# A four-layer graph network on one core: transposed adjacency as a second input, packed weights, neighbour scans placed elsewhere

## Chip, cores and metric

One NeuronCore of a Trainium2 chip runs the whole program. The metric is the device time of one execution in microseconds. Engines are called PE (TensorE, matrix products), DVE (VectorE), ACT (ScalarE), POOL (GpSimd) and SP (SyncE, whose queue issues the loads).

## What is computed

x is 1354 x 128, adj 1354 x 1354 with some five non-zero entries a row, the diagonal among them, all in fp32. Four pre-norm residual layers follow each other:

```
h = relu(layernorm(x)); x = x + L0(h, adj)   # 3 rounds: v = mlp(adj@u); u = mlp(adj@v); returns v
h = relu(layernorm(x)); x = x + L1(h, adj)   # degree-normalised aggregation, tanh/artanh maps, W
h = relu(layernorm(x)); x = x + L2(h, adj)   # laplacian, 4 nearest neighbours by distance, laplacian again
h = relu(layernorm(x)); x = x + L3(h, adj)   # 4 attention heads over the non-zero neighbours
```

mlp is three 128 x 128 products, each with bias and leaky ReLU. Only the last v is returned, so layer 0 is five aggregations with an MLP each.

## The kernel before

Rows are padded to 11 tiles of 128 (NT = 11, NP = 1408). A holds the adjacency by rows, A[:, t, :] is tile t; AT holds its transpose. In an aggregation AT is the streamed operand, since PE contracts over partitions. X is the residual, H the normalised rows, U the rows of the running round (U and H lie in the tile UH), R holds Z, T1 and T2, the MLP's activations by columns. Columns go in three chunks of 4, 4 and 3 tiles (512, 512, 384 columns), each with a PSUM bank of its own.

**Order of work.** Each engine has one program, written out by hand, and executes it in order; semaphores join them. Nothing is scheduled for the author.

**Loads.** SP issues x, tiles 0 to 3 of adj, 13 small transfers of early weights, the other 7 tiles, then 10 transfers of later weights (lines 501 to 527). All 23 weight transfers count on one semaphore, ld_w.

**Opening (stage 0).** DVE computes the layer norm (line 422 to 451), with squares on ACT and the root on POOL. Meanwhile PE transposes adj tile by tile (line 1325, 11 blocks a tile) and ACT copies each group out of PSUM into AT (line 564). Tiles 0 to 3 make chunk 0 complete, then come its 22 aggregation matmuls (line 300; an fp32 product runs as two instructions), tiles 4 to 7, the MLP of chunk 0 and so on:

```python
            for t in range(4, 8):
                transpose_tile(t)
            pe.wait_ge(ld_w, 16 * N_WEIGHTS)
            pe_l1(pe, 0, 0, 0)
```

**Stages 1 to 4.** Aggregation of a stage and the MLP of the last one are interleaved on PE (pe_stage, line 361). The MLP of a chunk goes PE product (310, 318, 325), ACT bias (339), DVE leaky ReLU (346), and DVE makes the new U (352, 357). PE and ACT run these in a hardware loop of two iterations with two stages each; DVE has them written out. Between dve_rest, which ends stage s − 1, and dve_stage, DVE scans one tile for its neighbours:

```python
            for s in range(1, LAST_STAGE + 1):
                dve_rest(dve, s - 1, (s - 1) % 2)
                dve_neighbours(link, EARLY + s - 1, SCR)
                dve_stage(dve, s, s % 2)
```

**Neighbour scan.** dve_neighbours (line 479) finds the up to 16 largest entries of a row and their columns in five passes over 1354 elements: max, max_index, match_replace, max, max_index (lines 480 to 484). The results, WG and IG, are first read in layer 2, in the plan of lines 912 to 926, which decides how layer 3 gathers. Before, tiles 0 to 2 are scanned ahead of the first MLP, 3 to 5 inside it, 6 to 9 in stages 1 to 4, tile 10 in layer 1 behind row 1. ACT in its idle times sums each row (573, 596) and counts its non-zeros (489, 491).

**Layers 1 and 2.** PE aggregates row tile by row tile (line 1374, 22 matmuls each; the tile of t − 2 is transposed at line 1363 between). In layer 1 DVE divides each row as it comes (834 to 838). In layer 2 ACT takes the rows; then follow z, its leaky ReLU on DVE (930), the distances (1442, 1443), and the four nearest per row (961).

## Time and profile before

| what | us |
|---|---|
| three runs | 653.29, 675.82, 680.27; median 675.82 |
| profiled execution, span | 654.1 (no other time is given with it) |
| PE busy | 550.8 (84%) |
| DVE busy | 432.7 (66%) |
| ACT busy | 283.7 (43%) |
| POOL busy | 194.5 (30%) |

The span is the time from the first to the last instruction of one profiled execution; a row of the timeline has start, busy time, engine, line, operation, written tile <- read tiles, shape and count, and in brackets the idle time before it with what ended it. PEclk is the granted clock of PE as a share of 2.4 GHz.

### The profile page before, as it was taken

To read this page: it belongs to the slowest core of one execution; us is meant where nothing else is said; L and a number is where in the kernel's file an instruction comes from. 1 tells how busy PE (TensorE), PEld (TensorE's weight loads), DVE (VectorE), ACT (ScalarE), POOL (GpSimd) and SP (SyncE) were. 2 spreads that over 40 slices of the span, in tenths; PEclk is the share of its full clock that TensorE was granted. 3 is DMA by queue.
4 is the path that set the end of the run, shared out by engine and by line. 5 is a ranking of instruction groups with operands and counts; after the bars stand their busy time and mean duration, and the time that the engine had idled before them with its cause. 6 is when DMAs were issued, how large, how long until landed. Compare 5 with 4: busy or idle time off the path is not lost.

```text
span 654.1 us, 7548 instructions
## 1 busy us (share of the span) xinstructions
PE 550.8 (84%) x2247; PEld 334.1 (51%) x2247; DVE 432.7 (66%) x1545; ACT 283.7 (43%) x820; POOL 194.5 (30%) x185
## 2 busy tenths in 40 slices
PE   4959899999997489149999979858958799999996
PEld 3526445455544489049633369854523354545443
DVE  7959753535353875680248973565389899999972
ACT  5324534434352425421400010121448688887882
POOL 3000000000000401210002347740488778777500
PEclk9979999999999599669959967867979899999999
DMA  7720000000000000000000011103335445544200
GB/s 250 300 76 0 1 0 1 0 0 0 0 0 0 2 0 1 1 1 1 2 0 1 17 37 50 52 25 122 125 97 138 133 120 139 157 128 110 60 6 11
DMA packets 21068, 35.35 MB, mean 54 GB/s; under 512 B 5681, under 2 KB 13509, under 8 KB 21028
## 3 DMA queue, kind: packets, MB, share of 16 engines
q0 software_dynamic: 8736, 19.65, 11.2%
q1 hardware_dynamic: 12292, 15.24, 6.7%
q8 instruction: 17, 0.28, 0.2%
q14 instruction: 23, 0.19, 0.1%
HBM read 44.01 MB, written 5.04 MB: 75 GB/s over the span
## 4 chain that ended last, share of the span: by engine, by line
PE 49%; DVE 24%; ACT 8%; POOL 6%; issue 5%; SPq 5%; DMA 2%; POOLq 0%; DVEq 0%
PE PS L300 17%; PE PS L1374 8%; DVE UH L1104 7%; PE PS L1442 6%; ACT A L734 5%; DVE UH L1124 4%; POOL XG L1282 4%; PE PS L1443 2%; PE PS L325 2%; PE PS L1505 2%; PE PS L310 2%; PE PS L318 2%; SPq L523 1%; PE PS L1511 1%; PE PS L1575 1%
## 5 line engine op out<-in xcount | busy, mean ns | idle before, releaser
L300 PE MATMUL PS<-AT,UH 128*128 128x512 f32 (+1 forms) x330 | 137.1, 559 | 0.9 <-ACT AT L564 0.9
L1312 POOL DMA_INDIRECT A<-tab,IGU x96 | 118.9, 1238 | 54.1 <-issue 52.3
L734 ACT ACTIVATE A<-A,EW 128x128 f32<-128x128 f32 x384 | 116.6, 388 | 25.9 <-DVE EW L1068 25.9
L1575 PE MATMUL PS<-A,ident 128*128 128x512 f32 x192 | 94.1, 616 | 9.1 <-ACT A L734 8.1
L300 PEld LDWEIGHTS PS<-AT,UH 128*128 128x128 f32 x330 | 62.1, 191 | 63.5 <-issue 50.3
L1374 PE MATMUL PS<-XG,AT 128*128 128x129 f32 (+1 forms) x484 | 62.7, 293 | 32.2 <-DVE XG L905 22.9
L1374 PEld LDWEIGHTS PS<-XG,AT 128*128 128x128 f32 x484 | 61.7, 209 | 32.6 <-issue 23.0
L1104 DVE SCALAR_TENSOR_TENSOR UH<-UH,aB 128x128 f32<-128x128 f32 x320 | 70.3, 288 | 0.0
L1251 POOL TENSOR_TENSOR st<-st,mhalf 128x11 f32<-128x11 f32 (+2 forms) x5 | 7.7, 1543 | 200.1 <-DVE st L796 199.0
L1575 PEld LDWEIGHTS PS<-A,ident 128*128 128x128 f32 x192 | 34.3, 193 | 61.2 <-ACT A L734 36.0
L346 DVE SCALAR_TENSOR_TENSOR R<-R 128x512 f32<-128x512 f32 (+1 forms) x30 | 19.2, 647 | 60.1 <-ACT R L339 60.1
L339 ACT ACTIVATE R<-PS,bcol 128x512 f32<-128x512 f32 (+1 forms) x30 | 19.5, 652 | 61.0 <-PE PS L318 39.2
L1124 DVE TENSOR_TENSOR UH<-A,AT 128x1536 f32<-128x1536 f32 (+1 forms) x22 | 42.8, 1946 | 0.1
L1453 PE MATMUL PS<-UH,AT 128*128 128x128 f32 x242 | 35.2, 312 | 4.6 <-DVE I L962 3.4
L1442 PE MATMUL PS<-R 128*128 128x512 f32 (+1 forms) x66 | 38.7, 672 | 0.0
L1282 POOL DMA_INDIRECT XG<-tab,I x33 | 33.4, 1011 | 12.7 <-issue 9.4
L1453 PEld LDWEIGHTS PS<-UH,AT 128*128 128x128 f32 x242 | 34.3, 228 | 5.1 <-DVE I L962 3.6
L1251 POOL TENSOR_TENSOR S<-S,phalf 128x4 f32<-128x4 f32 x11 | 11.1, 1007 | 82.6 <-DVE S L964 82.6
L961 DVE MAX8 V<-PS 128x8 f32<-128x1354 f32 x11 | 17.3, 1576 | 16.1 <-PE PS L1443 16.1
L1325 PE MATMUL PS<-ident,A 128*128 128x128 f32 x121 | 18.6, 317 | 9.6 <-DMA A<-in_adj 7.9
L1104 DVE DVE_READ_ACCUMULATOR UH<-UH,aB 128x1 f32 x320 | 26.1, 82 | 0.0
L333 ACT ACTIVATE R<-PS 128x512 f32<-128x512 f32 (+1 forms) x15 | 8.4, 560 | 40.1 <-PE PS L300 34.4
(251 smaller groups left out, 860.7 us busy)
## 6 DMA issues: line engine op xcount, KB each, us to landing
A<-in_adj SPq DMA_DIRECT2D x10, 677.0 KB, 8.8
tab<-AT SPq DMA_DIRECT2D x11, 322.0 KB, 2.8
A<-tab,IGU POOLq DMA_INDIRECT x96, 3.6
X<-in_x SPq DMA_DIRECT2D x1, 640.0 KB
out<-X SPq DMA_DIRECT2D x10, 64.0 KB
XG<-tab,I POOLq DMA_INDIRECT x33, 2.5
GW<-in_L_gnn_w SPq DMA_DIRECT2D x2, 256.0 KB, 10.9
tab<-UH SPq DMA_DIRECT2D x2, 256.0 KB, 2.3
```

The lines of the kernel that those rows point to most:

```text
L300: last = nc.tensor.matmul(bank(3 * kind + c, hi - lo), src[:, j, :], AT[:, j, lo:hi], start=(j == 0), stop=(j == NT - 1))
L339: nc.scalar.activation(dst[:, lo:hi], bank(5 + layer, hi - lo), ACT.Identity, bias=bcol[:, 2 * kind + layer - 1:2 * kind + layer]).then_in ...
L346: nc.vector.scalar_tensor_tensor(dst[:, lo:hi], dst[:, lo:hi], 0.01, dst[:, lo:hi], ALU.mult, ALU.max).then_inc(said, 1)
L734: ins = nc.scalar.activation(EG[:, k % NE, h * D:(h + 1) * D], GB[u % NG][:, k, HD:HD + D], ACT.Copy, scale=EW[:, T, g * GS + k, h:h + 1])
L1104: ins = nc.vector.scalar_tensor_tensor(TT[:, k, h * D:(h + 1) * D], src[:, k - a, h * D:(h + 1) * D], 0.0, aB[:, h * D:(h + 1) * D], ALU.m ...
L1124: rest = link.mark(nc.vector.tensor_tensor(TT[:, n:GS, :], G[:, n:GS, 0:HD], x1.unsqueeze(1).to_broadcast([P, GS - n, HD]), ALU.add))
L1282: pool.indirect_dma_start(G2[:, t % NEAR, k - 1, :], None, TAB2[:, :], bass.IndirectOffsetOnAxis(ap=I8[:, t, k:k + 1], axis=0))\
L1312: pool.indirect_dma_start(GB[u % NG][:, k, :], None, TAB3[:, :], bass.IndirectOffsetOnAxis(ap=IGU[:, T, at:at + 1], axis=0), bounds_check= ...
L1374: last = nc.tensor.matmul(bank(t % 6, n), AT[:, j, t * P:(t + 1) * P], src[:, j, 0:n], start=(j == 0), stop=(j == NT - 1))
L1442: nc.tensor.matmul(b, Z[:, t * P:(t + 1) * P], T1[:, lo:hi], start=True, stop=False)
L1453: ins = nc.tensor.matmul(bank(3 + t % 3, D), AT[:, j, t * P:(t + 1) * P], U[:, j, :], start=(j == 0), stop=(j == NT - 1))
L1575: nc.tensor.matmul(bank(b), ident[:, :], EG[:, k % NE, :], start=(g == 0 and k == 0), stop=(T == NT and g == 1 and k == GS - 1)).then_inc( ...
```

## The change

The host hands over five arrays in place of 26: x padded and laid out by partition, adj padded, adjT (its transpose, cut into three column chunks and laid out by partition), the early weights as one array of 1029 columns, the late ones as one of 3200. SP issues x, then adjT in nine pieces (three column chunks of three tile groups each, a semaphore a piece) with the early weights behind the first, then the 11 tiles of adj, then the late weights. Transposes, their evictions and the fills of padding are gone. The scans: none in stage 0, two in each of stages 1 to 4 (tiles 0 to 7), none in layer 1, and tiles 8 to 10 in layer 2 ahead of the plan. Row sums on ACT go three a stage (two in stage 4). The loops over stages are written out on PE and ACT.

```diff
+            sp.dma_start(X[:, :, :].rearrange("p t d -> p (t d)"), x).then_inc(ld_x, 16)
+            for c in range(NC):
+                lo, hi = cols(c)
+                for g, (a, b) in enumerate(GROUPS):
+                    n = hi - lo
+                    sp.dma_start(AT[:, a:b, lo:hi],
+                                 adjT[:, NT * lo + a * n:NT * lo + b * n].rearrange("p (j i) -> p j i", i=n))\
+                      .then_inc(ld_at[c][g], 16)
+                    if c == 0 and g == 0:
+                        sp.dma_start(WE[:, :], early).then_inc(ld_w, 16)
+            for t in range(NT):
+                sp.dma_start(A[:, t, :], adj[t * P:(t + 1) * P, :]).then_inc(ld_a[t], 16)
+            sp.dma_start(WR[:, :], late).then_inc(ld_r, 16)
...
+                if src is H and j in (0, 4, 8):
+
+                    pe.wait_ge(ld_at[c][j // 4], 16)
+                    if c == 0:
+                        pe.wait_ge(h_ready, j // 4 + 1)
...
             for s in range(1, LAST_STAGE + 1):
                 dve_rest(dve, s - 1, (s - 1) % 2)
-                dve_neighbours(link, EARLY + s - 1, SCR)
+                for t in (2 * s - 2, 2 * s - 1):
+                    dve.wait_ge(ld_a[t], 16)
+                    dve_neighbours(link, t, SCR)
                 dve_stage(dve, s, s % 2)
...
-                if t == 1:
-                    dve_neighbours(link, NT - 1, SCR)
...
+            for t in range(2 * LAST_STAGE, NT):
+                dve_neighbours(link, t, SCR)
             link(nc.vector.tensor_scalar(c16[:, :, :], WG[:, :, :], 0.0, None, ALU.is_gt))
...
             pe_agg(pe, 0, 0, 0, 0, NT, H)
-            for t in range(4, 8):
-                transpose_tile(t)
-            pe.wait_ge(ld_w, 16 * N_WEIGHTS)
+            pe.wait_ge(ld_w, 16)
+            pe_agg(pe, 0, 0, 1, 0, 5, H)
             pe_l1(pe, 0, 0, 0)
```

PE at the start of its program, before (here an fp32 product is one row):

```order
L1325 MATMUL PS<-ident,A 128x128 x44
L300 MATMUL PS<-AT,UH 128x512 x11
L1325 MATMUL PS<-ident,A 128x128 x44
L310 MATMUL PS<-R,W 128x512
L300 MATMUL PS<-AT,UH 128x512 x5
L318 MATMUL PS<-R,W 128x512
L300 MATMUL PS<-AT,UH 128x512 x3
L1325 MATMUL PS<-ident,A 128x128 x33
```

and in the changed kernel, where line 308 is the aggregation and lines 318, 326 and 333 the MLP's products:

```order
L308 MATMUL PS<-AT,UH 128x512 x16
L318 MATMUL PS<-R,WE 128x512
L308 MATMUL PS<-AT,UH 128x512 x3
L326 MATMUL PS<-R,WE 128x512
L308 MATMUL PS<-AT,UH 128x512 x3
L333 MATMUL PS<-WE,R 128x128 x4
L308 MATMUL PS<-AT,UH 128x384 x5
```

The transposes are gone from between the aggregations, and five matmuls of chunk 1 now stand ahead of the first MLP product.

DVE in the changed kernel, from the last new U of one stage to the first leaky ReLUs of the next (lines 488 to 492 are the scan, 354 the leaky ReLU):

```order
L365 SCALAR_TENSOR_TENSOR UH<-XG 128x384
L488 MAX WG<-A 128x8
L489 MAX_INDEX IG<-WG,A 128x8
L490 MATCH_REPLACE XG<-WG,A 128x1354
L491 MAX WG<-XG 128x8
L492 MAX_INDEX IG<-WG,XG 128x8
L488 MAX WG<-A 128x8
L489 MAX_INDEX IG<-WG,A 128x8
L490 MATCH_REPLACE XG<-WG,A 128x1354
L491 MAX WG<-XG 128x8
L492 MAX_INDEX IG<-WG,XG 128x8
L354 SCALAR_TENSOR_TENSOR R<-R 128x512 x2
```

and before:

```order
L357 SCALAR_TENSOR_TENSOR UH<-XG 128x384
L480 MAX WG<-A 128x8
L481 MAX_INDEX IG<-WG,A 128x8
L482 MATCH_REPLACE XG<-WG,A 128x1354
L483 MAX WG<-XG 128x8
L484 MAX_INDEX IG<-WG,XG 128x8
L346 SCALAR_TENSOR_TENSOR R<-R 128x512 x2
```

Five rows of one more tile have come in ahead of the leaky ReLUs.

## Rows read from the trace of the kernel before

**Rows 1.** Head of the page

```profile
span 654.1 us, 7548 instructions
```

**Rows 2.** PE in order of time, stages 0 to 3: start us, us, engine line op

```profile
7.91 2.58 PE L1325 MATMUL PS<-ident,A 128*128 128x128 f32 x11 [7.91 <-DMA A<-in_adj]
...
19.28 9.68 PE L300 MATMUL PS<-AT,UH 128*128 128x512 f32 x22 [0.89 <-ACT AT L564]
28.80 5.58 PE L1325 MATMUL PS<-ident,A 128*128 128x128 f32 x44
41.56 2.05 PE L310 MATMUL PS<-R,W 128*128 128x512 f32 x2 [7.18 <-ACT R L333]
...
73.78 1.16 PE L325 MATMUL PS<-W,R 128*128 128x128 f32 x8 [2.39 <-DVE R L346]
...
79.53 13.05 PE L300 MATMUL PS<-AT,UH 128*128 128x512 f32 x32
...
102.97 1.02 PE L300 MATMUL PS<-AT,UH 128*128 128x512 f32 x2
...
113.59 13.05 PE L300 MATMUL PS<-AT,UH 128*128 128x512 f32 x32
...
129.91 1.02 PE L318 MATMUL PS<-R,W 128*128 128x512 f32 x2
...
138.70 1.12 PE L318 MATMUL PS<-R,W 128*128 128x512 f32 x2 [0.65 <-DVE R L346]
...
147.66 13.05 PE L300 MATMUL PS<-AT,UH 128*128 128x512 f32 x32
```

**Rows 3.** Windows from the start: busy us of PE, PEld, DVE, ACT, POOL, PEclk, DMA share, GB/s

```profile
8.00:10.00 2.00, 2.00 (x10) 2.00 (x11) 1.86 (x7) 1.75 (x12) 0.67 (x1) 1.00 1.03 428
...
22.00:24.00 2.00, 2.00 (x6) 0.88 (x5) 1.97 (x3) 0.00 (x0) 0.00 (x0) 1.00 1.02 422
...
10.00:20.00 10.00, 7.54 (x38) 6.70 (x37) 9.60 (x22) 7.58 (x22) 4.74 (x15) 1.00 0.83 285
```

**Rows 4.** DVE in order of time, start and stage 2

```profile
5.94 0.69 DVE L422 TENSOR_REDUCE st<-X 128x4 f32<-128x512 f32 x1 [2.72 <-DMA X<-in_x]
...
10.51 0.87 DVE L451 TENSOR_SCALAR UH<-XG,st 128x128 f32<-128x128 f32 x4
...
114.87 1.56 DVE L480 MAX8 WG<-A 128x8 f32<-128x1354 f32 x1
...
121.49 1.56 DVE L484 FIND_INDEX8 IG<-WG,XG 128x8 uint32<-128x1354 f32 x1
128.32 0.69 DVE L346 SCALAR_TENSOR_TENSOR R<-R 128x512 f32<-128x512 f32 x1 [5.27 <-ACT R L339]
```

**Rows 5.** ACT in order of time, stage 2

```profile
111.03 1.37 ACT L596 ACTIVATE JUNK<-A 128x1408 f32 x1
...
124.10 0.60 ACT L333 ACTIVATE R<-PS 128x512 f32<-128x512 f32 x1 [3.79 <-PE PS L300]
```

**Rows 6.** PE in order of time, layer 1

```profile
223.29 10.38 PE L1374 MATMUL PS<-XG,AT 128*128 128x129 f32 x66 [9.31 <-DVE XG L812]
...
236.18 2.62 PE L1374 MATMUL PS<-XG,AT 128*128 128x129 f32 x22
241.68 0.33 PE L1363 MATMUL PS<-ident,UH 128*128 128x128 f32 x1 [2.88 <-DVE UH L838]
241.85 4.26 PE L1374 MATMUL PS<-XG,AT 128*128 128x129 f32 x22
```

**Rows 7.** DVE in order of time, layer 2

```profile
289.09 0.24 DVE L912 TENSOR_SCALAR c<-WG 128x176 f32<-128x176 f32 x1
...
293.47 0.20 DVE L926 CAST IGU<-away 128x88 uint32<-128x88 f32 x1
318.81 0.69 DVE L930 SCALAR_TENSOR_TENSOR R<-R 128x512 f32<-128x512 f32 x1 [25.14 <-ACT R L670]
```

**Rows 8.** Window of the distance matmuls, layer 2

```profile
334.00:336.00 2.00, 2.00 (x4) 0.78 (x3) 1.87 (x4) 0.00 (x0) 0.02 (x1) 0.50 0.00 0
```

More of the change, by code:

```diff
@@ L45 @@
 FAR = 1 << 20
-EARLY = 6
 SLOPE = 0.01
@@ L115, in cols, with build @@
     return CHUNKS[c][0] * P, CHUNKS[c][1] * P
-def build(nc, x, adj, v_unused, uW1, ub1, uW2, ub2, uW3, ub3, vW1, vb1, vW2, vb2, vW3, vb3,
-          hW, hb, lW1, lb1, lW2, lb2, gw1, gw2, ga, gWlin, gw, out):
+def build(nc, x, adj, adjT, early, late, out):
     with ExitStack() as ctx:
@@ L496, in _ @@
         def _(sp):
-            def rows(t):
-                return P if t < NT - 1 else LAST
-            full = NT - 1
-            sp.dma_start(X[:, 0:full, :], x[0:full * P, :].rearrange("(t p) d -> p t d", p=P)).then_inc(ld_x, 16)
-            sp.wait_ge(pads, 2)
-            sp.dma_start(X[0:LAST, full, :], x[full * P:N, :]).then_inc(ld_x, 16)
-            def load_tiles(a, b):
-                for t in range(a, b):
-                    sp.dma_start(A[0:rows(t), t, 0:N], adj[t * P:t * P + rows(t), :]).then_inc(ld_a[t], 16)
@@ L574, in rowsum @@
                                      accum_out=st[:, ROWSUM, t:t + 1]).then_inc(rowsum_ready, 1)
-            for t in range(0, 4):
-                transposed(t)
-            for t in range(4, 8):
-                transposed(t)
-            act.wait_ge(ld_w, 16 * N_WEIGHTS)
+            act.wait_ge(ld_w, 16)
             act_agg(act, 0, 0, 0)
@@ L583, in _ @@
             act_bias(act, 0, 0, 0, 2)
[L584 to L585 removed]
             act_agg(act, 0, 0, 1)
             act_bias(act, 0, 0, 1, 1)
[L588 to L589 removed]
             act_agg(act, 0, 0, 2)
[L592 to L608 removed]
+            for s in range(1, LAST_STAGE + 1):
+                act_rest(act, s - 1, (s - 1) % 2)
+                for t in range(3 * (s - 1), min(3 * s, NT)):
+                    rowsum(t)
+                act.wait_ge(rowsum_ready, min(3 * s, NT))
+                act_count(act, 2 * (s - 1))
+                act_count(act, 2 * (s - 1) + 1)
+                act_stage(act, s, s % 2)
             act_rest(act, LAST_STAGE, 0)
+            act.wait_ge(ld_r, 16)
             def squares(dst, src, ready, base, said):
@@ L1351, in _ @@
             pe_agg(pe, 0, 0, 2, 5, NT, H)
-            with pe.Fori(0, ROUNDS - 1) as r:
-                pe_stage(pe, 2 * r + 1, 1)
-                pe_stage(pe, 2 * r + 2, 0)
+            for s in range(1, LAST_STAGE + 1):
+                pe_stage(pe, s, s % 2)
             pe_rest(pe, LAST_STAGE, 0)
@@ L1617, with rows, heads @@
     from concourse.bass_utils import run_bass_kernel_spmd as _run
+    f = {k: _np.asarray(v) for k, v in inputs.items()}
+    def rows(a):
+        return _np.broadcast_to(a.reshape(1, -1), (P, a.size))
+    def heads(a):
+        return a.transpose(1, 0, 2).reshape(P, HEADS * D)
+    x = _np.zeros((NP, D), _np.float32)
+    x[:N] = f["x"]
+    adj = _np.zeros((NP, NP), _np.float32)
+    adj[:N, :N] = f["adj"]
+    by_col = adj.T.reshape(NT, P, NP).transpose(1, 0, 2)
+    u, v, g = "L0_gnn_uv_", "L0_gnn_vu_", "L3_gnn_"
+    packed = {
+        "x": x.reshape(NT, P, D).transpose(1, 0, 2).reshape(P, NT * D),
+        "adj": adj,
+        "adjT": _np.concatenate([by_col[:, :, cols(c)[0]:cols(c)[1]].reshape(P, -1) for c in range(NC)], 1),
+        "early": _np.concatenate([f[u + "W1"], f[u + "W2"], f[u + "W3"], f[v + "W1"], f[v + "W2"], f[v + "W3"],
+                                  rows(f[u + "b3"]), rows(f[v + "b3"])]
+                                 + [f[k].reshape(P, 1) for k in (u + "b1", u + "b2", v + "b1", v + "b2", "L2_gnn_b1")], 1),
+        "late": _np.concatenate([rows(f["L1_gnn_b"]), rows(f["L2_gnn_b2"]), f["L1_gnn_W"], f["L2_gnn_W1"],
+                                 f["L2_gnn_W2"], heads(f[g + "w1"]), heads(f[g + "w2"]), rows(f[g + "a"]),
+                                 heads(f[g + "Wlin"]), f[g + "w"].reshape(HEADS, P, D).transpose(1, 0, 2).reshape(P, HD)], 1),
+    }
     nc = _bacc.Bacc("TRN2", target_bir_lowering=False, num_devices=1)
     arrays, args = {}, []
-    for name in _INS:
-        a = _np.ascontiguousarray(inputs[name])
+    for name, a in packed.items():
+        a = _np.ascontiguousarray(a)
         arrays[f"in_{name}"] = a
```

119 lines of the change are left out of this document (24 added, 95 removed).

## Prediction

> **What bounds the kernel now.** I read the page's head first (654.1 us of span, [rows 1]), then TensorE (PE) in order of time through layer 0. Layer 0 has one opening stage (stage 0) and four more of one pattern. In [rows 2] the reader is to see three things. First, PE spends the opening on transposing the adjacency and on waiting: 11 transposes from 7.91, the aggregation of column chunk 0 only at 19.28, and a wait of 7.18 us before the first MLP product at 41.56, which needs one early weight but waits for all 23 weight transfers. Second, from the block of 32 aggregation matmuls that starts at 79.53 the pattern repeats: 113.59, 147.66, so 34.07 us a stage. Third, in that pattern PE waits only 0.65 us (138.70). So after the opening PE sets the time of layer 0, and before it the order of loads and transposes does. VectorE (DVE) shows the second resource that matters: one tile's neighbour scan takes 121.49 + 1.56 − 114.87 = 8.2 us [rows 4]. In layer 1 one scan holds PE up, and in layer 2 DVE waits 25.14 us for ScalarE (ACT) [rows 6, 7].
>
> **The opening (gain).** Removed are 121 transposes, their 33 evictions on ACT, three scans ahead of the MLP and three inside it, and the wait for all weights. What is left of stage 0 on PE, in columns streamed: chunk 0 and 1 are 44 matmul instructions of 512 (11 tiles, two passes each, as the x22 of 19.28 shows), chunk 2 is 22 of 384, three MLP products of 512 are 6 instructions, and the third product of chunk 0 is 8 of 128. That is 25,600 + 8,448 + 1,024 = 35,072 columns. The block of 32 (24 of 512, 8 of 384: 15,360 columns) takes 13.05 us, 0.85 ns a column; the x22 of 19.28 takes 0.86 [rows 2]. That makes 29.8 to 30.2 us; the small overlap of neighbouring groups brings it to 29.6.
>
> When may it start? It needs H of chunk 0, which DVE had at 10.51 + 0.87 = 11.38, 5.44 us after it found x loaded at 5.94 [rows 4]. Now one transfer brings x, issued first, with no fill before it and no second piece: I put its landing at 4.6 (between 3.5 and 5.9), H of chunk 0 at 10.0 and the first matmul at 10.2.
>
> PE starts slowly. The window at 8 us gives a granted clock of 1.00, which is 2.4 GHz [rows 3], yet the 11 transposes of 7.91 take 2.58 us, 235 ns each, against 127 ns each for the 44 at 28.80 [rows 2]. After the 9.31 us wait of layer 1 the first 66 matmuls take 10.38 us, where the pace of later rows (2.62 for 22, overlapping by 0.05) would give 7.7 [rows 6], a loss of 2.7. I take 2.3 for the start, bounds 0 and 2.7. The Trainium skill, "TensorE: Matmul & The Clock Gate", section "Part 1: The HAM clock gate", has the idle array at 1.2 GHz by default until activity releases the gate. By the granted clock column the sum would have nothing here, by the page some microseconds; the durations side with the page.
>
> So stage 0 ends at 10.2 + 29.6 + 2.3 = 42.1, if the data keep up. They are x 0.72, the early weights 0.53, then transposed chunks of 2.88, 2.88 and 2.16 MB, 9.2 MB in all. Long runs went at 422 GB/s, and the mean between 10 and 20 us, with the small weight transfers in it, was 285 [rows 3]. From 2 us on, 285 GB/s brings chunk 0 in by 16.5, chunk 1 by 26.6, chunk 2 by 34. PE reaches the last part of each at about 19, 30 and 40. So even the slower rate hides the load. A's tiles follow at 0.72 MB each: tiles 0 and 1 by 39 at 285 GB/s, while DVE wants them at about 54. Nobody waits behind them on SyncE's queue, the late weights land last (18.7 MB, 68 us at 285) and are first used in layer 1.
>
> From the start of a stage to its block of 32 are 113.59 − 102.97 = 10.6 us [rows 2]. The block of stage 1 comes at 42.1 + 10.6 = 52.7 instead of 79.53. This is a gain of **26.8 us**; it includes the 2.39 us wait on DVE at 73.78, whose cause, the scan of tile 5, is gone.
>
> **Stages 1 to 4 (cost).** Each now carries two scans in DVE's queue where it had one. The first starts 114.87 − 113.59 = 1.3 us behind the block's start. With one, DVE is free at 123.05 and waits 5.27 us for ACT until 128.32 [rows 4]. With two it is free at 131.2. The leaky-ReLU of chunk 0 waits behind them, and PE's second MLP product of chunk 0, at 129.91 [rows 2], waits for it: 131.2 + 0.69 + 0.05 = 131.95. PE works in order, so it stands 2.05 us. The next leaky-ReLU follows from that product through ACT's bias, and six aggregation matmuls (2.6 us) cover it as before. Four stages: **+8.2 us**, bounds 0 and the whole second scan each time, 4 x 8.2. I take the value at the queue's own slack. ACT gets one more row sum a stage in the first ones, 1.37 + 0.19 us [rows 5]; it has 3.79 us of idle time there, so nothing. The unrolled loops add code but no wait that the row of 66 matmuls, which is straight code too, would show.
>
> **Layer 1 (gain).** The scan of tile 10 behind row 1 goes. It cost PE the 2.88 us wait at 241.68, and behind it 4.26 us for 22 matmuls in place of 2.62 [rows 6]. The row at 236.18, ahead of the scan's effect, shows no wait with the same small DVE work behind it, so nothing else is late: **−4.5 us**.
>
> **Layer 2 (no cost).** Three scans, 24.6 us, come behind the norm and ahead of the plan. DVE has been done at 293.47 + 0.20 and next works at 318.81 [rows 7]: 293.67 + 24.6 = 318.3, half a microsecond before ACT releases it. The cover is PE's row aggregation, which asks nothing of DVE. Without that cover it would cost up to 24.6; as the rows stand 0 to 1.
>
> Sum on the profiled execution: 654.1 − 26.8 + 8.2 − 4.5 = **631.0 us**, a gain of 23.1. The page gives a span and no time of its own beside it; of the three runs (653.29, 675.82, 680.27) the lowest is within a microsecond of it, and the median is 21.7 above. Nothing in the profile tells where the 21.7 come from, so I leave them in: the time forecast against the median is 675.82 − 23.1 = 652.7, and against the lowest run it is 630.
>
> **Rivals.**
> Slow loads, no change. The transposed slices arrive as runs of 2 KB where A's rows had 5.4, and twice the bytes of adjacency cross. If they came at 140 GB/s, half the mean of [rows 3], chunk 2 would land at 67.7 and stage 0 end at about 70; the block of stage 1 comes at 80.6, the opening gains nothing, and the total is 654.1 + 1.1 + 8.2 − 4.5 = 659 (681 against the median). For: the mean of 285 shows that mixed transfers cost rate. Against: it is already half the 422. It decides below about 200 GB/s, where the last slice lands at 48 in place of 40.
>
> Slower clock, slower kernel. Each new stand of PE could drop the granted clock for a good part of the stage. In the distance matmuls PE is busy without a break at a granted 0.50 [rows 8], so load alone does not hold the clock. At half clock 20 us of a stage stream 10 us' worth, four stages lose 40: 631 + 40 = 671 (693 against the median). It decides at 9 us a stage. Against it: the 2.39 us wait of 73.78 was followed by the usual pace, 13.05 for the block of 32, while the 2.88 us one of 241.68 cost 1.6.
>
> Larger gain. If the second scan's delay were hidden in part and the distance matmuls kept the full clock, 8 + 7 us more would go: 616 to 623 (638 to 645).
>
> Milder disappointment: the opening gains, but the delayed product in each stage pushes the steps behind it too, so that PE stands 4 us a stage in place of 2, and in layer 2 the scans outlast their cover by 3. The total is 631 + 8 + 3 = 642 (664). It is still faster than before by 12.
>
> **Chances.** Forecast 0.66, larger gain 0.08, the milder disappointment 0.12, slow loads 0.10, slower clock 0.04. About 2% is what a measurement of this kernel can tell from no change, 13 us here. The forecast, the larger gain and most of the milder case (0.11 of it) are faster by about that or more: 0.85. Within 2% is 0.12 (slow loads and the rest), slower 0.03, the clock case down to its point of decision. The range runs from 624, the gain against the lowest run with a clock a little kinder, to 662, the milder case against the median.
>
> **What would show it.** Of the changed kernel: PE's first aggregation near 10, each part of chunk 0 waiting little on DMA, the first block of 32 of stage 1 near 52.7; 36.1 us from block to block; a PE wait of about 2 us at the second product of chunk 0 on DVE in each of four stages; in layer 1 no wait between rows; in layer 2 DVE ending its third scan and the plan just before the z tiles come. DMA waits past 20 us, or a granted clock of 0.5 inside stages 1 to 4, would make the forecast wrong, as would scans slower than 8.2 us while the loads still run.

## The result, and the profile after

The changed kernel took 635.84 us in the median of four runs (626.5 to 640.89), beside 664.56 for four runs of the kernel before (651.31 to 680.27): a ratio of 0.9611 with a 95% interval of 0.9535 to 0.9686. It is faster, and the time lies in the forecast's range of 624 to 662, but the forecast of 652.7 was 16.9 us too high. In both kernels the runs spread by some per cent with the mean granted clock of PE; a ratio compares the undisturbed runs of both sides alone, so it isn't the quotient of the medians.

Two views of the changed kernel's page, its head and its DMA issues. The profiled execution took 640.89 us by its own time; the columns of the issues are count, KB each, and us from issue to landing.

```profile
span 639.0 us, 7173 instructions
PE 538.7 (84%) x2126; PEld 315.5 (49%) x2126; DVE 431.1 (67%) x1542; ACT 267.7 (42%) x787; POOL 195.3 (31%) x185
...
GB/s 338 394 420 22 1 2 0 0 1 0 0 1 0 2 1 0 1 1 1 1 0 1 16 55 54 52 7 215 46 124 131 135 123 151 145 118 122 52 5 13
...
AT<-in_adjT SPq DMA_DIRECT2D x4, 1024.0 KB, 11.1
...
X<-in_x SPq DMA_DIRECT2D x1, 704.0 KB, 4.1
```

The span is 15.1 us shorter than that of [rows 1]. The shares of the engines are almost those of before (PE 84% both times), so they don't tell where the time went. The rate of the first three slices (16 us each) does tell that the loads flow: 338, 394, 420 GB/s, then 22 and next to nothing until the middle.

PE in order of time, changed kernel, the rows that answer to [rows 2] and [rows 6]:

```profile
10.47 16.82 PE L308 MATMUL PS<-AT,UH 128*128 128x512 f32 x32 [10.47 <-DVE UH L459]
27.13 1.02 PE L318 MATMUL PS<-R,WE 128*128 128x512 f32 x2
...
52.56 13.05 PE L308 MATMUL PS<-AT,UH 128*128 128x512 f32 x32
...
71.03 1.13 PE L326 MATMUL PS<-R,WE 128*128 128x512 f32 x2 [1.98 <-DVE R L354]
72.00 2.74 PE L308 MATMUL PS<-AT,UH 128*128 128x512 f32 x6
...
88.89 13.04 PE L308 MATMUL PS<-AT,UH 128*128 128x512 f32 x32
...
107.36 1.12 PE L326 MATMUL PS<-R,WE 128*128 128x512 f32 x2 [1.98 <-DVE R L354]
108.32 4.44 PE L308 MATMUL PS<-AT,UH 128*128 128x512 f32 x6
...
126.91 13.05 PE L308 MATMUL PS<-AT,UH 128*128 128x512 f32 x32
...
210.43 9.49 PE L1307 MATMUL PS<-XG,AT 128*128 128x129 f32 x66 [9.31 <-DVE XG L769]
...
225.00 2.62 PE L1307 MATMUL PS<-XG,AT 128*128 128x129 f32 x22
```

The 7.18 us wait for weights is gone, and the first MLP product follows the first block at 27.13. Stage 1's block of 32 starts at 52.56 where it was 79.53. From there a stage lasts 36.33, then 38.02 us, where it was 34.07: each has a stand of 1.98 us on DVE's leaky ReLU, and behind most of these the next six matmuls take 4.44 us, not 2.74. A stand costs more than the wait that the row shows: the first stage is 36.33 − 34.07 = 2.26 us longer, 1.98 of waiting and 0.28 in which the products around the stand no longer overlap.

DVE in order of time, changed kernel, beside [rows 4] and [rows 7]:

```profile
4.89 0.69 DVE L430 TENSOR_REDUCE st<-X 128x4 f32<-128x512 f32 x1 [4.89 <-DMA X<-in_x]
...
9.46 0.87 DVE L459 TENSOR_SCALAR UH<-XG,st 128x128 f32<-128x128 f32 x4
...
53.84 1.56 DVE L488 MAX8 WG<-A 128x8 f32<-128x1354 f32 x1
...
68.69 1.56 DVE L492 FIND_INDEX8 IG<-WG,XG 128x8 uint32<-128x1354 f32 x1
70.29 0.69 DVE L354 SCALAR_TENSOR_TENSOR R<-R 128x512 f32<-128x512 f32 x1
...
270.59 1.56 DVE L488 MAX8 WG<-A 128x8 f32<-128x1354 f32 x1
...
299.66 0.21 DVE L883 CAST IGU<-away 128x88 uint32<-128x88 f32 x1
300.50 0.69 DVE L887 SCALAR_TENSOR_TENSOR R<-R 128x512 f32<-128x512 f32 x1 [0.63 <-ACT R L635]
```

Two scans fill DVE from 53.84 to 70.25, and the leaky ReLU starts at once behind them: that is the 1.98 us that PE stands. In layer 2 the scans fit into what was 25.14 us of waiting, with 0.63 us to spare.

The granted clock (last column but two) in windows of the changed kernel, behind the stand of stage 2, behind that of stage 3, and in the distance matmuls; the columns are those of [rows 3]:

```profile
108.00:110.00 2.00, 2.00 (x5) 0.73 (x4) 0.69 (x1) 0.69 (x1) 0.00 (x0) 0.60 0.00 0
146.00:148.00 2.00, 2.00 (x4) 0.91 (x3) 0.29 (x1) 0.69 (x1) 0.00 (x0) 0.50 0.00 0
310.00:318.00 8.00, 8.00 (x11) 2.35 (x9) 3.52 (x5) 0.00 (x0) 0.54 (x1) 0.50 0.00 0
318.00:330.00 12.00, 12.00 (x16) 3.92 (x15) 4.95 (x6) 0.60 (x4) 1.48 (x2) 0.50 0.00 1
```

So PE runs at 1.2 GHz for 3.4 us behind three of its four stands (at 108.4, 145.9, 183.5; not at 72), each a loss of 1.7, and for 20.5 us in the distance matmuls. The kernel before had 13.7 us of that in its distances. What this costs is read from the stage's own length, from its first fp32 product (one with 128 rows) to its last: 53.31 us here and 50.26 in the kernel before, against 44.06 in experiment 3, whose distances have no half clock. That makes 9.2 us lost here and 6.2 before.

### The profile page after: what moved, and what is told of

It reads as the page before. It is cut to its first block, busy times and chain, and to the rows that moved or that the text cites. A ratio compares the mean times of both kernels' runs of the same rounds, so it can differ in the third digit from the quotient of the medians.

```text
span 639.0 us, 7173 instructions
## 1 busy us (share of the span) xinstructions
PE 538.7 (84%) x2126; PEld 315.5 (49%) x2126; DVE 431.1 (67%) x1542; ACT 267.7 (42%) x787; POOL 195.3 (31%) x185
## 3 DMA queue, kind: packets, MB, share of 16 engines
HBM read 52.56 MB, written 5.04 MB: 90 GB/s over the span
## 4 chain that ended last, share of the span: by engine, by line
PE 44%; DVE 34%; ACT 8%; POOL 6%; issue 5%; DMA 2%; POOLq 0%; DVEq 0%
PE PS L308 11%; PE PS L1307 9%; DVE UH L1061 7%; PE PS L1377 6%; ACT A L699 5%; DVE UH L1081 5%; POOL XG L1239 4%; PE PS L1378 2%; PE PS L326 2%; PE PS L1440 2%; DVE IG L489 2%; DVE XG L490 2%; DVE IG L492 2%; PE PS L333 2%; DVE WG L491 2%
## 5 line engine op out<-in xcount | busy, mean ns | idle before, releaser
L308 PE MATMUL PS<-AT,UH 128*128 128x512 f32 (+1 forms) x330 | 143.2, 579 | 10.5 <-DVE UH L459 10.5
L308 PEld LDWEIGHTS PS<-AT,UH 128*128 128x128 f32 x330 | 64.3, 198 | 77.1 <-issue 63.8
L1307 PE MATMUL PS<-XG,AT 128*128 128x129 f32 (+1 forms) x484 | 60.3, 286 | 32.2 <-DVE XG L860 22.8
L1307 PEld LDWEIGHTS PS<-XG,AT 128*128 128x128 f32 x484 | 59.4, 202 | 32.6 <-issue 23.0
L1061 DVE SCALAR_TENSOR_TENSOR UH<-UH,WR 128x128 f32<-128x128 f32 x320 | 70.3, 287 | 0.0
L347 ACT ACTIVATE R<-PS,WE 128x512 f32<-128x512 f32 (+1 forms) x30 | 19.5, 651 | 70.6 <-PE PS L326 45.9
L1377 PE MATMUL PS<-R 128*128 128x512 f32 (+1 forms) x66 | 40.9, 708 | 0.0
L360 DVE TENSOR_TENSOR XG<-PS,WE 128x512 f32<-128x512 f32 (+1 forms) x15 | 9.7, 647 | 26.4 <-PE PS L333 26.4
L326 PE MATMUL PS<-R,WE 128*128 128x512 f32 (+1 forms) x30 | 16.4, 632 | 11.4 <-DVE R L354 11.4
```

The source lines that it names most:

```text
L308: last = nc.tensor.matmul(bank(3 * kind + c, hi - lo), src[:, j, :], AT[:, j, lo:hi], start=(j == 0), stop=(j == NT - 1))
L326: nc.tensor.matmul(bank(7, hi - lo), W0[:, 3 * kind + 1, :], T1[:, lo:hi], start=True, stop=True).then_inc(l2_done, 1)
L347: nc.scalar.activation(dst[:, lo:hi], bank(5 + layer, hi - lo), ACT.Identity, bias=bcol[:, 2 * kind + layer - 1:2 * kind + layer]).then_in ...
L1061: ins = nc.vector.scalar_tensor_tensor(TT[:, k, h * D:(h + 1) * D], src[:, k - a, h * D:(h + 1) * D], 0.0, aB[:, h * D:(h + 1) * D], ALU.m ...
L1307: last = nc.tensor.matmul(bank(t % 6, n), AT[:, j, t * P:(t + 1) * P], src[:, j, 0:n], start=(j == 0), stop=(j == NT - 1))
L1377: nc.tensor.matmul(b, Z[:, t * P:(t + 1) * P], T1[:, lo:hi], start=True, stop=False)
```

## The experiments

Each kernel ran on a chip together with the kernel before. Their medians are of 4 to 12 runs; the kernel before had medians of 658 to 666 and lowest runs of 650 to 651 there. "Without the distance stretch" means a profiled span less what the half clock cost in the distances: 654.1 − 6.2 = 647.9 for the kernel before, 639.0 − 9.2 = 629.8 for the changed one.

**1. Kernel before, early weights on a semaphore of their own.**

```diff
-N_WEIGHTS = 23
+N_WEIGHTS = 13
...
-                sp.dma_start(W12[:, i, :], w).then_inc(ld_w, 16)
+                sp.dma_start(W12[:, i, :], w).then_inc(ld_r, 16)
...
+            pe.wait_ge(ld_r, 160)
```

> The kernel before, with the late weights on a semaphore of their own, so that the first MLP product waits for 13 early transfers alone. Theory (order of loads and transposes sets the opening, and DVE's three scans are next behind the weights): the 7.18 us wait of PE ahead of the first product shrinks, but DVE is busy with scans until 37.9, so the first leaky ReLU moves from 44.5 to 38 and all behind it with it: 6.5 us less, 647.6 on the span of the profile before. Rival (PE's own work is the bound, the wait is covered later): no change. A quarter of the 26.8 us of the opening would then be the weights' wait.

Measured: median 649.92, ratio 0.9868 (0.9701 to 1.0034), span 652.2. PE in order of time:

```profile
35.36 1.10 PE L310 MATMUL PS<-R,W 128*128 128x512 f32 x2 [1.38 <-ACT R L333]
...
66.73 1.67 PE L325 MATMUL PS<-W,R 128*128 128x128 f32 x8 [3.04 <-DVE R L346]
...
74.15 13.05 PE L300 MATMUL PS<-AT,UH 128*128 128x512 f32 x32
```

The wait of 7.18 falls to 1.38 and the block comes at 74.15, 5.4 earlier. Of 5.8 us less waiting, the later stand takes 0.65 back (3.04 for 2.39). The weights are a fifth of the opening's gain, a little less than the quarter expected. At the whole the interval includes no change: in the profiled run 3.0 of the 5.4 went to a longer stretch at half clock in the distances (20.5 for 13.7 us; the stage takes 53.23 for 50.26).

**2. Kernel before, scans placed as in the changed one.** The scans of tiles 0 to 5 in the opening and that of tile 10 in layer 1 are left out there.

```diff
-            for t in range(3):
-                dve.wait_ge(ld_a[t], 16)
-                dve_neighbours(link, t, SCR)
...
-                dve_neighbours(link, EARLY + s - 1, SCR)
+                for t in (2 * s - 2, 2 * s - 1):
+                    dve.wait_ge(ld_a[t], 16)
+                    dve_neighbours(link, t, SCR)
...
+            for t in range(2 * LAST_STAGE, NT):
+                dve_neighbours(link, t, SCR)
```

> The kernel before with the scans placed as in the changed one (none in stage 0, two in each of stages 1 to 4, three in layer 2), transposes and loads as before. Theory: opening 1.7 to 2.4 us less (the wait on DVE at 73.8 goes), each of four stages 2.0 us more from a PE wait at the second product of chunk 0, and behind some of these waits 3.4 us at the half clock (1.7 us each, 0 to 3 of them), layer 1 4.5 less: in sum +1 to +6 us, 655 to 660. Rival (the placement of the scans is where the gain comes from): 10 us or more less, 644 or below.

Measured: median 656.71 of ten runs, ratio 1.0057 (0.9995 to 1.012), span 652.8 with no stretch in the distances. PE:

```profile
96.86 1.12 PE L318 MATMUL PS<-R,W 128*128 128x512 f32 x2 [1.98 <-DVE R L346]
97.82 4.43 PE L300 MATMUL PS<-AT,UH 128*128 128x512 f32 x6
```

The stand of 1.98 comes four times, three of them with 3.4 us at half clock behind. Without the distance stretch it is 652.8 against 647.9: the placement by itself costs 4.9 us, and its gains (tile 10, three scans ahead of the MLP) are in that already. The rival, that the placement brings the gain, is out.

**3. Changed kernel, the last two operations of the second scan moved behind the first and second leaky ReLU of chunk 0.**

```diff
-                    dve_neighbours(link, t, SCR)
-                dve_stage(dve, s, s % 2)
+                    dve_neighbours(link, t, SCR, 0, 5 if t % 2 == 0 else 3)
+                dve_leaky(dve, s, 0, 1)
+                dve_neighbours(link, 2 * s - 1, SCR, 3, 4)
+                dve_leaky(dve, s, 0, 2)
+                dve_neighbours(link, 2 * s - 1, SCR, 4, 5)
+                dve_l3(dve, s, s % 2, 0)
+                dve_leaky(dve, s, 1, 1)
```

The last two arguments of dve_neighbours say which of its five operations run.

> The changed kernel with the last two of the ten scan instructions of a stage moved behind the first and the second leaky ReLU of chunk 0. Theory: the PE waits of 1.98 us at the second product of chunk 0 go in all four stages (7.9 us) and with them the half-clock stretches of stages 2 to 4 (1.7 us each): 8 to 13 us less than the changed kernel, span 626 to 631 against its 639.0; stage period 34.1. Rival 1 (the clock falls by itself, not behind the waits): 8 us less and the stretches at half clock inside the stages stay. Rival 2 (the two moved instructions delay the steps behind them): less than 4 us.

Measured: 614.74, 617.5, 625.45 and 652.07; the profile is of the second, span 615.4. PE:

```profile
86.50 13.05 PE L308 MATMUL PS<-AT,UH 128*128 128x512 f32 x32
...
120.56 13.05 PE L308 MATMUL PS<-AT,UH 128*128 128x512 f32 x32
```

The stage is 34.06 us, as before the change, with all ten scan operations in it; no stand on the scan and no half clock is left in the stages. 639.0 − 615.4 = 23.6 is 9.0 of stands (4 x 2.26), 5.1 behind them, 9.2 of distance stretch, and 0.3. Layer 1 begins at 196.18 in place of 210.43, 14.2 us earlier, which is the first two of these. So the stands' price is shown. The distance stretch wasn't removed by this edit, it was only absent from the profiled run: another ran 652.07 at a mean clock of 0.881, and experiment 15 profiled such a run.

**4. Changed kernel, tiles of adj loaded ahead of adjT.**

```diff
             sp.dma_start(X[:, :, :].rearrange("p t d -> p (t d)"), x).then_inc(ld_x, 16)
+            for t in range(NT):
+                sp.dma_start(A[:, t, :], adj[t * P:(t + 1) * P, :]).then_inc(ld_a[t], 16)
             for c in range(NC):
...
-            for t in range(NT):
-                sp.dma_start(A[:, t, :], adj[t * P:(t + 1) * P, :]).then_inc(ld_a[t], 16)
             sp.dma_start(WR[:, :], late).then_inc(ld_r, 16)
```

> The changed kernel with the 11 tiles of adj issued ahead of the nine pieces of its transpose. Theory (data are covered only because the transposed chunks are read first): at 400 GB/s 7.9 MB more stand ahead, chunk 0 is whole at about 31, PE begins near 25 and ends stage 0 at 55 to 57 in place of 42: 13 to 15 us more than the changed kernel. Rival (the removal of transposes is all that counts, the order of the loads does not): within 3 us of the changed kernel.

Measured: median 645.3 of four, ratio 0.9818 (0.9701 to 0.9934), span 643.2, no distance stretch. PE:

```profile
26.71 15.83 PE L308 MATMUL PS<-AT,UH 128*128 128x512 f32 x32 [26.71 <-DMA AT<-in_adjT]
...
67.81 13.05 PE L308 MATMUL PS<-AT,UH 128*128 128x512 f32 x32
```

PE starts 16.2 us later and the block comes 15.25 later; the whole is 13.4 us more than 629.8, since only two of its four stands have half clock behind them and not three (1.7 less). The second input pays because it is read first: with the same bytes in the other order more than half of the opening's gain is lost.

**5. Kernel before, tile 10's scan in layer 2.**

```diff
-                if t == 1:
-                    dve_neighbours(link, NT - 1, SCR)
...
+            dve_neighbours(link, NT - 1, SCR)
             link(nc.vector.tensor_scalar(c16[:, :, :], WG[:, :, :], 0.0, None, ALU.is_gt))
```

> The kernel before with only the scan of tile 10 moved, from behind row 1 of layer 1 to ahead of the plan in layer 2. Theory: PE's wait of 2.88 us and the half-clock stretch behind it (1.6 us) go, 4.5 us less at an equal clock elsewhere; in layer 2 one scan of 8.2 us lies in 25 us of waiting. Rival (the rows behind are late for another reason, or the scan costs the same in layer 2): less than 2 us.

Measured: median 647.81 of five (645.9 to 671.62), ratio 0.9899 (0.9827 to 0.9971). In layer 1 all rows now take 2.62 us with no wait between. The profiled execution was the longest of the five, and its windows say why:

```profile
312.00:324.00 12.00, 10.81 (x46) 6.12 (x46) 4.81 (x9) 5.81 (x11) 0.00 (x0) 0.96 0.01 2
324.00:380.00 56.00, 56.00 (x69) 18.06 (x69) 25.43 (x37) 2.09 (x14) 8.02 (x8) 0.50 0.00 0
380.00:392.00 12.00, 12.00 (x27) 3.87 (x25) 10.66 (x20) 0.60 (x4) 2.01 (x2) 0.95 0.08 23
```

PE is busy all the time and yet stays at 1.2 GHz for 58 us, most of the distance stage, which takes 70.24 us in place of 44.06: 26.2 us are lost. Runs of one kernel differ by up to 38 us, and their mean clocks fit this (0.926 in the run of 650.74, 0.875 in that of 688.42); in which stage the unprofiled ones lost it isn't recorded.

**6. Experiment 3 with tile 10 scanned twice in layer 2.** It takes away the cover that the forecast named for the three scans.

```diff
             for t in range(2 * LAST_STAGE, NT):
                 dve_neighbours(link, t, SCR)
+            dve_neighbours(link, NT - 1, SCR)
```

> The changed kernel with the split scans, and with tile 10 scanned twice in layer 2 (same output, 8.2 us more of DVE ahead of the plan). Theory 1: the cover in layer 2 is used up to 0.6 us, so 7.6 us of the scan are exposed, PE stands for them ahead of the distance matmuls, the granted clock falls there, and the distance stage then runs 10 us or more at the half clock: 7.6 + 5 to 10 more than the same kernel with one scan of tile 10 (615.4 span), 628 to 634. It tells whether a stand ahead of the distances sets off the half-clock stretch that the profiles show in some runs only. Rival (the stretch has nothing to do with what PE did before it): 7.6 more and no stretch, 623.

Measured: median 641.12 of ten (629.7 to 662.8), ratio 0.9691 (0.9624 to 0.9757), span 632.1. PE:

```profile
295.43 4.50 PE L1362 MATMUL PS<-R,negs 128*128 128x512 f32 x6 [8.28 <-ACT R L640]
...
299.77 2.51 PE L1364 MATMUL PS<-negs,R 128*128 128x1 f32 x22
```

The wait is 8.28 where it is 1.19 without the fourth scan: 7.1 of the 8.2 us are exposed, so the three scans of the change just fit. The fastest run is 15 above experiment 3's fastest, more than 7.1, and the rival's 623 was reached by none of the ten. In the profile PE was at half clock for 6.8 us from within the longer wait on (292.4), which puts the distances 2.0 us later still, and again for 17.1, which makes them 51.59 us long for 44.06. So a scan past the cover cost about twice what it exposes. Whether the wait also brings on the second stretch isn't shown, as experiment 3 has such stretches in some runs without it.

**7. Experiment 3 with three filler products in the 1.19 us wait.** The question was whether that wait brings on the stretch in the distances.

```diff
+            for _ in range(3):
+                nc.tensor.matmul(PS[:, 7, 256:512], ident[:, :], GW[:, 0, 0:256], start=True, stop=True)
```

> The changed kernel with the split scans, and with three idle products of 256 columns (results never read) on PE in its 1.2 us wait ahead of the squares' products, just before the distance stage. Theory (the time spread of runs comes from a half-clock stretch in the distance matmuls, set off by little PE activity just before): the spread shrinks, all runs within 2 us of 616, at no cost (1.3 us of work in a wait of 1.2). Rival 1 (the stretch is set off by the 22 one-column products behind it): spread as before, 615 to 652. Rival 2 (the spread has another seat than the distance stage): the same.

Measured: 615.51, 617.48, 617.62, 617.73, 626.38, 638.96, 652.61. In the profile (of the run of 626.38) the wait is gone, and PE still has 20.5 us at half clock from 295.28 on, in the distances. The spread stayed, so the wait is not what brings it on. That theory fell.

**8. Kernel before, PE's and ACT's loops written out.**

```diff
-            with pe.Fori(0, ROUNDS - 1) as r:
-                pe_stage(pe, 2 * r + 1, 1)
-                pe_stage(pe, 2 * r + 2, 0)
+            for s in range(1, LAST_STAGE + 1):
+                pe_stage(pe, s, s % 2)
```

> The kernel before with the stage loops of PE and ACT written out, nothing else. Theory: no change, stage period 34.07 as before. Rival (loop ends or register waits cost on PE, or the longer code costs instruction loads): stage period differs by 0.3 us or more, or gaps ended by issue on PE inside the stages.

Measured: 653.12 to 686.7 in twelve runs, median 673.09; ratio 1.0066 (0.9999 to 1.0133). Its profile, span 675.6, again has 58.0 us at half clock in the distances, which take 70.27 us; the stage is 34.08 with the wait of 0.65, as before. Writing the loops out gains nothing that can be measured.

**9. Experiment 3, the distances' 33-row products widened to 128 rows.** The rows added are zeros, so the sum is the same.

```diff
-ins = nc.tensor.matmul(b, OW[0:TWO + 1, :], SQ[0:TWO + 1, lo:hi], start=False, stop=True)
+ins = nc.tensor.matmul(b, OW[:, :], SQ[:, lo:hi], start=False, stop=True)
```

> The changed kernel with split scans, and in the distance stage the 33 product instructions over 33 rows now over all 128 rows (the added weights are zero: same result, same columns, same time each). Theory 1 (the clock judges PE's work by how much of the array is used, and these thin products hold it down): the stretch of 14 to 58 us at the half clock in the distances goes, all runs within 3 us of 616. Rival (rows do not count; the stretch depends on what came before or on chance): spread as of the split kernel, 615 to 652.

Measured: median 612.09 of six, 607.18 to 615.41, ratio 0.9345 (0.9271 to 0.942), span 610.4. PE at the start of the distances, in experiment 3:

```profile
293.83 1.11 PE L1383 MATMUL PS<-R 128*128 128x512 f32 x2
...
297.88 1.13 PE L1383 MATMUL PS<-R 128*128 128x512 f32 x2
```

and here:

```profile
293.94 1.11 PE L1383 MATMUL PS<-R 128*128 128x512 f32 x2
...
296.91 1.02 PE L1383 MATMUL PS<-R 128*128 128x512 f32 x2
...
300.50 1.12 PE L1383 MATMUL PS<-R 128*128 128x512 f32 x2 [0.54 <-DVE I L925]
...
303.98 1.13 PE L1383 MATMUL PS<-R 128*128 128x512 f32 x2 [0.34 <-DVE I L925]
```

The rows are the first products of one tile after the other. A tile takes PE 4.05 to 4.07 us in experiment 3, with no wait. Here the first takes 2.97; from the third on PE waits for DVE, whose two passes over a tile (lines 924 and 925) come every 3.49 us and now set the pace. So the expectation's "same time each" was wrong: the wider products are the faster ones. No run of six was over 615.41. That is the theory's forecast; but two of the six, 615.41 and 614.88, had a mean clock of 0.926 where the profiled one had 0.938, which is some 15 us more at half clock at a place that no profile shows.

**10. Experiment 3, one product in place of the 22 one-column ones ahead of the distances.** This leaves out the norms of all tiles but one and uses tile 0's for all.

```diff
-            for t in range(NT):
-                ins = nc.tensor.matmul(PS[:, 6, t:t + 1], T2[:, t * P:(t + 1) * P], negs[:, 0:1], start=True, stop=True)
+            ins = nc.tensor.matmul(PS[:, 6, 0:NT], T2[:, 0:P], negs[:, 0:NT], start=True, stop=True)
```

> The changed kernel with split scans, with one product in place of the 22 one-column instructions for the squared norms. All row tiles then use the norms of tile 0, which is not what the reference wants; everything else is as before. Theory 2 (the 2.5 us of one-column products count as idle and set off the half clock, which then lasts): no stretch, all runs within 3 us of 613 (615.4 less 2.3 of work). Rival: spread as of the split kernel.

Measured: median 615.55 of six, 612.1 to 616.71, ratio 0.9412 (0.9365 to 0.9459), no half clock in the profile's distances (span 610.2).

**11. Experiment 3 with six filler products of 256 columns behind the one-column ones.**

```diff
+            for _ in range(6):
+                nc.tensor.matmul(PS[:, 7, 256:512], ident[:, :], GW[:, 0, 0:256], start=True, stop=True)
             pe.wait_ge(z2_ready, NC)
```

> The changed kernel with split scans, with six idle products of 256 columns (2.6 us, results never read) behind the one-column products and ahead of the distances. Theory 2 (little activity just before sets it off): they keep the clock, all runs near 618. Rival (theory 1, or chance): 618 to 655. It separates the set-off from what keeps the clock down.

Measured: median 618.61 of six, 617.59 to 621.37, ratio 0.9462 (0.9412 to 0.9512), no half clock in the profile's distances (span 616.0). Experiments 9 to 12 ran on one chip, and experiment 3 itself did not run on it. The kernel before had five of eleven runs at 677 to 687 on it and experiment 12 a stretch of 23.9 us, so that chip isn't free of them, but for 10 and 11 a control on the same chip is missing.

**12. Experiment 3 with fillers in PE's three long waits,** those at the start and ahead of the first rows of layers 1 and 2.

```diff
+            pe.wait_ge(consts, 2)
+            for _ in range(27):
+                nc.tensor.matmul(PS[:, 7, 0:P], ident[:, :], ident[:, :], start=True, stop=True)
             pe_agg(pe, 0, 0, 0, 0, NT, H)
...
+            for _ in range(10):
+                nc.tensor.matmul(PS[:, 6, 0:512], ident[:, :], GW[:, 0, 0:512], start=True, stop=True)
...
+            pe.wait_ge(ln_centred, nth(2, 0) + 1)
+            for _ in range(6):
+                nc.tensor.matmul(PS[:, 6, 0:512], ident[:, :], GW[:, 0, 0:512], start=True, stop=True)
```

> The changed kernel with split scans, and with idle products on PE in three waits: 27 of 128 columns before the first aggregation, 10 of 512 in the wait of layer 1, 6 of 512 at the end of the wait of layer 2. Theory (each stage that starts after a wait loses 1.8 to 2.7 us at 1.2 GHz): the first 32 aggregation instructions take 14 in place of 16.7, the 66 of layer 1 and of layer 2 7.8 in place of 9.6 and 9.7; together 5 to 6 us less than the split kernel, 610 where no stretch falls in the distances. Rival (only real work or longer work lifts the clock, or the fillers delay what they precede): 0 to 2 us, or slower.

Measured: median 622.5 of four, 615.91 to 624.0, ratio 0.9482 (0.9392 to 0.9573), span 621.8. PE:

```profile
1.66 8.43 PE L1283 MATMUL PS<-ident 128*128 128x128 f32 x54 [1.66 <-POOL ident L1190]
...
10.32 13.97 PE L308 MATMUL PS<-AT,UH 128*128 128x512 f32 x32 [0.24 <-DVE UH L459]
...
193.33 1.16 PE L1316 MATMUL PS<-XG,AT 128*128 128x129 f32 x8 [0.72 <-DVE XG L775]
...
251.15 7.88 PE L1316 MATMUL PS<-XG,AT 128*128 128x128 f32 x66
```

At the start and in layer 2 the block behind the fillers is at full pace: 13.97 for 16.67 us, 7.88 for 9.82. So these two slow starts are the price of the waits ahead of them. In layer 1 the fillers gained nothing: the first rows now wait three times for DVE (0.72, 0.67 and 0.21 us), which the slow start had covered. The distances begin 4.4 us earlier (289.47 for 293.83), less than the 5 to 6 expected. The profiled run gave it back with 23.9 us at half clock in the distances, which take 54.81 us.

**13 and 14. The kernel before and the changed one, both with the widened products of experiment 9.** They compare the change where neither side has the long stretch; the distances take 39.54 and 37.87 us in the two profiles.

> The kernel before with the 33-row products of the distance stage over all 128 rows, nothing else. Theory (these products keep the clock down once it has fallen; the spread of 650 to 688 us comes from there): no run over 652, spread below 10 us, and 6 us less in the distances even at the full clock (3.5 us a tile in place of 4.07): 640 to 648. Rival (the spread of the kernel before has another seat): some runs stay above 660.

> The changed kernel with the same widening. Against the kernel before with it, the change is worth what its parts say without the distance clock: 27.0 of the opening less 7.9 of waits less 3 to 5 of half clock behind them plus 4.5 to 5.4 of layer 1, 19 to 22 us: 620 to 627. Rival (the change is worth more, as the medians of before and after say, 29): 615 or below.

Measured: 13 median 644.62 of six (642.34 to 646.63), ratio 0.9836 (0.9777 to 0.9896), span 643.1. 14 median 623.3 of six (619.42 to 624.51), ratio 0.9501 (0.944 to 0.9563), span 620.8. Each ratio is against the kernel before. The change is worth 644.62 − 623.3 = 21.3 us here (22.3 by the spans), with all four stands in it and half clock behind two of them. In 13 a stand of 2.38 had half clock behind it, which the profile of the kernel before doesn't show behind its stand of 2.39 [rows 2]:

```profile
73.23 1.16 PE L325 MATMUL PS<-W,R 128*128 128x128 f32 x8 [2.38 <-DVE R L346]
...
76.80 3.37 PE L300 MATMUL PS<-AT,UH 128*128 128x512 f32 x6
...
80.67 13.05 PE L300 MATMUL PS<-AT,UH 128*128 128x512 f32 x32
```

**15. Experiment 3 once more,** as a control on the chip of experiments 13, 14 and 16, which have the widened products. It is no control for 9 to 12, which ran on another.

> The changed kernel with split scans once more, as a control beside the others: runs from 614 to 652, some above 620 with a mean clock below 0.93. Rival (on this chip there is no spread, and the narrow spread of the widened kernels says nothing): all within 3 us.

Measured: 616.01, 616.98, 617.16, 625.54, 626.65, 642.31, 652.31. The profile is of the last, span 650.1. The same window of it and of experiment 3:

```profile
296.00:340.00 44.00, 44.00 (x54) 14.00 (x54) 21.17 (x31) 1.49 (x10) 5.59 (x6) 0.50 0.00 1
```

```profile
296.00:340.00 44.00, 42.69 (x95) 15.05 (x94) 37.27 (x57) 2.98 (x20) 11.05 (x11) 1.00 0.02 7
```

The same code on two chips, with another clock: 54 matmuls in 44 us, or 95. The upper one kept 1.2 GHz for 88.7 us, 77.0 of them in the distances, and two tiles of it begin at

```profile
298.56 2.07 PE L1383 MATMUL PS<-R 128*128 128x512 f32 x2
...
305.98 2.07 PE L1383 MATMUL PS<-R 128*128 128x512 f32 x2
```

That is 7.42 us a tile in place of 4.07, 1.82 times and not twice, though PE waits for nobody inside the distances at either clock. Why it isn't twice is open. Over the stage that is 78.77 for 44.06 us, and 34.7 us is also all that the span differs by (650.1 − 615.4).

**16. Experiments 3, 9 and 12 together.**

> Split scans, products over all 128 rows, and idle products in the three waits. Theory: the gains add, 5 us of clock at three starts on top of the 612 us of the split and widened kernel: 604 to 608, no stretch in the distances. Rival (the fillers let the clock fall elsewhere, as the stretch in the distances of the kernel with fillers alone could mean): 612 or more.

Measured: median 608.1 of six, 604.14 to 609.71, ratio 0.928 (0.9221 to 0.9338), span 606.1. It beats both kernels in every run.

## Why the prediction was right and wrong

**The mechanism held.** Term by term, on the profiled executions:

| step | forecast | measured |
|---|---|---|
| opening, stage 1's block | 79.53 to 52.7: −26.8 | 52.56: −27.0 |
| four stands on the second scan | +8.2 | a stage 36.33 for 34.07: 4 x 2.26 = +9.0 |
| half clock behind the stands | not in the sum | 3 x 1.7 = +5.1 |
| layer 1, tile 10's scan | −4.5 | no wait: −4.5; first 66 matmuls 9.49 for 10.38: −0.9 |
| layer 2, three scans under cover | 0 | 0.63 to spare: 0 |
| half clock in the distances | unchanged | 20.5 for 13.7 us, the stage 53.31 for 50.26: +3.0 |
| span | 631.0 | 639.0 |

The measured terms sum to −15.3, the span fell by 15.1. The opening came out to 0.2 us because its errors cancelled, which is luck. x landed at 4.89 (4.6 forecast), and the slow start cost 16.82 less the 13.97 of experiment 12, so 2.9 and not 2.3; stage 1's first products came at 42.85 for 42.1. But its block followed after 9.7 us and not 10.6, since the 0.65 us wait that later stages have ahead of their blocks isn't there. The bound of 2.7 for that start came from layer 1's 10.38 us, which is no clean case: experiment 12 shows waits for DVE there once the clock is up. That loads are no bound was right, and experiment 4 shows how much hangs on their order.

**The step that failed** is the last one: "Nothing in the profile tells where the 21.7 come from, so I leave them in: the time forecast against the median is 675.82 − 23.1 = 652.7". The 21.7 were not a part of the program that the change would leave in place. They are time at half clock in the distances, from 0 to 77 us of it by the profiles here, and they come and go from run to run. The runs of 675.82 and 680.27 themselves have no profile, so for them this is inferred. The nearest one is experiment 8, the kernel before with its loops written out: its span of 675.6 is 21.5 above 654.1, and its distances take 20.0 us longer (70.27 for 50.26). A median of three was a thin base too: a fourth run of the kernel before came at 651.31 and took the median to 664.56, and it had medians of 658 to 666 where it ran 11 to 23 times. [rows 8] showed a window of that stretch at a clock of 0.50 in the very profile; its length, 13.7 us, was in the trace, and the rival of a larger gain had put 7 us on it, but as a gain only. The changed kernel's four runs had mean clocks of 0.919 to 0.934, so no long stretch among them. Set against the profiled execution or the lowest run, the same gain gives 630 to 631, some 5 us below the median measured; 652.7 is that 631.0 with the 21.7 on top.

**The term that was mis-sized** is the stand. Its wait was right (1.98 us for 2.05), its cost of 2.26 was 0.2 more; its effect on the clock had been put into a rival only, and there as 10 us a stage. It is 1.7 us, behind 10 of 16 such stands of 1.98 us (in the changed kernel and experiments 2, 4 and 14). The argument against that rival, that the 2.39 us wait of 73.78 was followed by the usual pace, rested on one case: in experiment 13 the same place did have it.

**The rivals.** Slow loads: out, PE waits for no part of the adjacency; the first piece of the transpose landed at 7.66, ahead of H, and the ninth at 27.03. Slower clock: its mechanism is there, at a sixth of the price. Larger gain: out as a forecast, but experiment 3 shows that it is to be had, by 14 us in the stages. Milder disappointment: 3.5 us a stage in place of its 4, and what came on top of the forecast's 2 was the clock for the most part and not, as it had it, delayed steps; layer 2 was covered. That the measured time lies in the stated range says little for the sum, since the range was drawn over both bases, from 624 against the lowest run to 662 against the median.

Where neither side has a long stretch the change is worth 21.3 us (13 against 14) beside the 23.1 forecast, and 647.9 − 629.8 = 18.1 on the two first profiles, where three stands have half clock behind them and not two. In the listed medians it is 28.7, since the kernel before had the longer stretches among its runs.

## What to carry to other kernels

Where runs of one kernel spread by some per cent, look for the place where the granted clock is 0.50 before forecasting a time, and forecast against runs without it; the spread belongs to that place and not to the change. A scan or other long step on an engine that works in order can be cut between two operations, so that the short step that others wait for goes in between: four stands of 2 us cost 14 us here, the cut nothing. And an input laid out twice by the host pays in full only if the copy that is needed first is also read first: in the other order more than half of the opening's gain was gone.

## What the hardware did that was not expected

- PE can be busy without a break and stay at 1.2 GHz for 14 to 77 us of the distances (44 us in one window of experiment 15, with PE busy for 44.00). Three edits of the code just ahead of or in that stage each gave six runs of six with none of the long stretches: widening the 33-row products (9), dropping the one-column products (10), wide fillers behind them (11). Without them 2 of 4, 4 of 7 and 3 of 7 runs (3, 15, 7) were over 625 us. For the widening the evidence is strong: 24 runs of four kernels (9, 13, 14, 16) on two chips, with experiment 15 beside them on one of the two, spread by 4 to 8 us each, and the profiles of 13 and 16 have no more than 3.4 us at half clock in the distances. For 10 and 11 it is six runs each on a chip where experiment 3 wasn't run. What sets a stretch off is not settled: the fillers of experiment 12, in other places, did not prevent one of 23.9.
- A product with 128 rows in place of 33 made the stage faster at the full clock as well: PE takes 2.97 us for a tile in place of 4.05, the stage 37.89 us in place of 44.06 as DVE's pace of 3.49 then bounds it, and 615.4 − 610.4 = 5.0 reached the end. Why the narrow product is the slower one no run here shows.
- The granted clock reads 1.00 at the start, yet durations there are those of half the clock until PE has worked for a while: 16.67 us for the first 32 products, 13.97 when fillers ran since 1.66. In the changed kernel the first products of 512 columns start 0.85 us apart up to 16.2 us and 0.43 apart from there on, and the trace's first record of the clock is at 16.22; a window ahead of the first record reads 1.00. With the fillers of experiment 12 both come at 6.1 to 6.2. So a 1.00 ahead of the first record is no measurement. The Trainium skill, "TensorE: Matmul & The Clock Gate", section "Part 1: The HAM clock gate", has the idle array at 1.2 GHz by default until activity releases it. The durations agree with it, and the clock column of the same rows doesn't.
